# An attention block and a ternary feed-forward layer: a deeper pipeline while the weights are made

**Trace summary.** The page is one execution under the profiler, slowest core; times in us unless marked ns, Lnnn a source line. Parts: engine busy times, 40 slices in busy tenths (PEclk is TensorE's granted clock), DMA queues, the critical chain, the costliest instruction groups (busy, mean ns, idle before and its releaser), DMA issues.

```text
span 1332.4 us, 16441 instructions; the slowest of 8 cores (1324.8 to 1332.4 us)
## 1 busy us (share of the span) xinstructions
PE 1138.4 (85%) x5868; PEld 546.8 (41%) x5868; DVE 535.8 (40%) x926; ACT 385.1 (29%) x657; POOL 76.3 (6%) x138
## 2 busy tenths in 40 slices
PE   0265546667998999999999999999999999999997
PEld 0232224333444444444444444444444444444443
DVE  3476765666434341434243424332333243322221
ACT  3444636664113320332023202320232024201300
POOL 1000100000010001000100010001000100000000
PEclk9998759999999999999999999999999999999999
DMA  9843573231153016101710161017101720141001
GB/s 260 266 118 111 158 193 108 79 112 64 64 164 89 17 64 191 47 17 64 189 48 17 64 174 64 16 64 171 67 17 63 155 82 17 48 126 63 1 32 48
DMA packets 66801, 123.66 MB, mean 93 GB/s; under 512 B 38017, under 2 KB 39041, under 8 KB 66706
## 3 DMA queue, kind: packets, MB, share of 16 engines
q1 hardware_dynamic: 49778, 65.55, 18.6%
q0 software_dynamic: 16944, 57.06, 12.1%
HBM read 72.69 MB, written 41.94 MB: 86 GB/s over the span
## 4 chain that ended last, share of the span: by engine, by line
PE 81%; issue 5%; DVE 4%; ACT 4%; DMA 3%; SPq 3%; ACTq 0%; DVEq 0%; POOL 0%; POOLq 0%
PE bank L834 33%; PE bank L849 32%; PE bank L776 8%; DMA xn2T<-xn_d 2%; DVE tern L642 1%; PE bank L819 1%; PE bank L867 1%; ACT w L452 1%; PE bank L753 1%; PE bank L807 1%; ACT xnT L370 1%; PE bank L762 1%; DVE tern L636 1%; PE bank L778 1%; SPq L275 1%
## 5 line engine op out<-in xcount | busy, mean ns | idle before, releaser
L834 PE MATMUL bank<-xn2T,w 128*128 128x512 bf16 x2048 | 463.0, 381 | 7.2 <-DMA xn2T<-xn_d 7.2
L849 PE MATMUL bank<-w,r 128*128 128x512 fp8e4 x2048 | 446.1, 379 | 0.0
L464 ACT ACTIVATE r<-bank 128x512 bf16<-128x512 f32 x256 | 152.8, 597 | 636.6 <-PE bank L834 636.6
L849 PEld LDWEIGHTS bank<-w,r 128*128 128x128 bf16 x2048 | 200.3, 98 | 240.5
L834 PEld LDWEIGHTS bank<-xn2T,w 128*128 128x128 bf16 x2048 | 199.0, 98 | 237.0 <-issue 13.2
L648 DVE TENSOR_TENSOR r<-r 128x1024 bf16<-128x1024 bf16 x128 | 88.5, 692 | 331.1 <-ACT r L464 331.1
L654 DVE TENSOR_TENSOR bank<-bank,srow 128x512 f32<-128x512 f32 x64 | 44.7, 699 | 285.0 <-PE bank L849 285.0
L776 PE MATMUL bank<-wod,xnT 128*128 128x512 bf16 x512 | 124.4, 387 | 9.1 <-DVE carry L546 7.1
L807 PE MATMUL bank<-ident,tern 128*128 128x128 bf16 x256 | 28.3, 281 | 86.5 <-DVE tern L642 85.1
L776 PEld LDWEIGHTS bank<-wod,xnT 128*128 128x128 bf16 x512 | 50.0, 99 | 71.2 <-issue 15.4
L819 PE MATMUL bank<-dg,tern 128*128 128x128 bf16 x256 | 36.9, 232 | 45.3 <-ACT w L452 38.3
(11 more groups left out here) (83 smaller groups left out, 662.4 us busy)
## 6 DMA issues: line engine op xcount, KB each, us to landing
x_d<-xa POOLq DMA_DIRECT2D x32, 512.0 KB, 2.9
xf<-x_d SPq DMA_DIRECT2D x32, 512.0 KB, 3.5
y_out<-xf POOLq DMA_DIRECT2D x32, 512.0 KB, 3.0
xa<-x_in POOLq DMA_DIRECT2D x28, 512.0 KB, 7.7
xf<-wfc SPq DMA_DIRECT2D x20, 512.0 KB, 3.5
xn_d<-xn POOLq DMA_DIRECT2D x32, 256.0 KB, 2.4
wu_w<-wproj SPq DMA_DIRECT2D x12, 512.0 KB, 12.8
wu_w<-wfc SPq DMA_DIRECT2D x12, 512.0 KB, 4.3
```

The source lines that it names most:

```text
L464: sc.activation(out=r2[:, hc], in_=pF[(HCH * i + hc) % 3][:], func=AF.Relu).then_inc(a_relu, 1)
L834: last = te.matmul(pF[n % 3][:], w1[:, hc, dc], xn2T[:, dc], start=(dc == 0), stop=(dc == DCH - 1))
L849: last = te.matmul(pO[n % 2][:], r2[:, hc, P * (s % 4):P * (s % 4) + P], w2[:, 4 * half:4 * half + 4, hc], start=(hc == 0), stop=(hc == HC ...
```

**Timings so far.**

| | before |
|---|---|
| time, median of 3 runs (range) | 1333.4 us (1332.31 to 1374.53) |
| profiled execution: time; span of its slowest core | 1333.92 us; 1332.4 us |
| busy share: TensorE, VectorE, ScalarE | 85%, 40%, 29% |
| instructions of TensorE, VectorE, ScalarE | 5868, 926, 657 |
| DMA traffic | 123.66 MB, mean 93 GB/s |

**Computes.**

```python
def attn(x):
    delta = sigmoid(x @ W_t.T + b_t) * 0.99 + 0.01
    Bu = x @ W_b.T + b_b                       # 16 states
    h = scan(exp(A * delta), Bu)               # h[s] = a[s] * h[s-1] + Bu[s]
    return (h @ W_c.T + b_c + x * D) @ W_o.T + b_o

def bitlinear(x, w):
    scale = clip(mean(abs(w), axis=1), 1e-5, None)
    return x @ (clip(round(w / scale), -1, 1) * scale).T

def ffn(x):
    r = relu(bitlinear(x, w_fc) + gate * (x @ v.T @ fast_b.T @ u.T))
    return bitlinear(r * r, w_proj)

x = x + attn(layernorm(x))
x = x + ffn(layernorm(x))
```

**Change tried.** While the weights are made, TensorE now takes unit u - 1 and ScalarE evicts unit u - 2 in the step in which VectorE rounds unit u. `w_fc` units alternate between two pairs of banks, and each half of a unit has its own signal. The first layer of tile 0 runs seven units behind in place of four. `W_o` times `W_c` is made in four parts over steps 12 to 15. The pieces of the attention get new numbers, 0 to 33 in place of 0 to 28, and for the later tiles piece n is put at chunk n; before, two pieces lay on every three chunks. The loads of the first 11 units stand ahead of `W_o`, and the last eight units use five buffers, two of them those of `x`. `srow` is copied after the last squares of tile 0. The diff, cut to its core:

```diff
@@ shared constants and maps @@
-LAG = 4
-LEAD0 = 26
+LAG = 7
+LEAD0 = 22
...
-    return (u - (NU - 8)) % 3
+    return (0, 1, 2, 11, 12)[(u - (NU - 8)) % 5]
...
-        if u == NPJ:
-            return NPJ
-        return NPJ + 2 * (u - 1 - NPJ) + half + 1
+        if u < NPJ + 2:
+            return NPJ - 1 + half
+        return NPJ + 2 * (u - 2 - NPJ) + half + 1
+    def fold_bank(u, half):
+        return pO[half] if u % 2 == 0 else pY[half]
...
-        return u if u < 13 else u - 3 if 16 <= u < NPJ else -1
+        return u + 4 if u < 12 else u - 1 if u >= 17 else -1
...
-        if i == 0:
-            return unit_no - LEAD0
-        return unit_no // 3 * 2 + unit_no % 3 if unit_no % 3 < 2 else -1
+        return unit_no - LEAD0 if i == 0 else unit_no
@@ SyncE and GpSimd: loads @@
+            elif SLOT[u] >= 11:
+                sy.wait_ge(a_n2, SLOT[u] - 8)
+                sy.wait_ge(d_x1s[SLOT[u] - 9], 16)
...
+        for u in range(4):
+            load_unit(u)
...
-        for u in range(4):
-            load_unit(u)
...
-        for u in range(4, 8):
+        for u in range(4, 11):
             load_unit(u)
...
-        for u in range(8, NU):
+        for u in range(11, NU):
             load_unit(u)
-            if u == NPJ + 9:
+            if u == NPJ + 12:
                 load_xn2T(0)
...
+                if s == 6:
+                    g.wait_ge(v_tn, NU)
@@ ScalarE @@
             if pos == 6:
+                rstd1(b)
+            if pos == 7:
                 evict1(2 * a + 1)
-                rstd1(b)
-            if pos == 9:
+            if pos == 10:
                 scan_in(a)
-            if pos == 10:
+            if pos == 12:
                 decay(a)
-            if pos == 11:
                 evict1(2 * b)
-            if pos == 12:
+            if pos == 14:
                 evict1(2 * b + 1)
-            if pos == 15:
+            if pos == 16:
                 scan_in(b)
-            if pos == 16:
+            if pos == 18:
                 decay(b)
-            if pos == 19:
+            if pos == 23:
                 rstd2(a)
-            if pos == 21:
+            if pos == 26:
                 norm2(2 * a)
-            if pos == 22:
+            if pos == 27:
                 norm2(2 * a + 1)
-            if pos == 25:
+            if pos == 29:
                 rstd2(b)
-            if pos == 27:
+            if pos == 32:
                 norm2(2 * b)
-            if pos == 28:
+            if pos == 33:
                 norm2(2 * b + 1)
...
         def evict_w(u):
-            sc.wait_ge(p_wt, u + 1)
...
+                sc.wait_ge(p_wt, u + 1)
...
+                    sc.wait_ge(p_wt, NPJ + 2 * (u - NPJ) + half + 1)
...
-                                  in_=pO[half][:].rearrange("p (c t) -> p c t", t=P),
+                                  in_=fold_bank(u, half)[:].rearrange("p (c t) -> p c t", t=P),
...
+        attention(1, 0)
...
         for u in range(NU):
-            if u >= NPJ + LAG:
-                relu(0, u - NPJ - LAG)
-            if u:
-                evict_w(u - 1)
+            if u >= 2:
+                evict_w(u - 2)
+            attention(first_pos(u), 0)
...
-            attention(first_pos(u), 0)
-            attention(place(0, u - NPJ - LAG), 1)
+            c = u - NPJ - LAG
+            attention(place(0, c), 1)
+            if c >= 1:
+                relu(0, c - 1)
+        evict_w(NU - 2)
+        relu(0, HCH - LAG - 1)
@@ VectorE @@
             if pos == 0:
                 stats1(a)
-            if pos == 2:
+            if pos == 3:
                 norm1(a)
-            if pos == 4:
+            if pos == 5:
                 stats1(b)
-            if pos == 7:
+            if pos == 8:
                 norm1(b)
-            if pos == 9:
+            if pos == 11:
                 sigmoid(a)
-            if pos == 11:
+            if pos == 14:
                 scan(a)
-            if 14 <= pos < 18:
-                residual(4 * a + pos - 14)
-            if pos == 15:
+            if pos == 17:
                 sigmoid(b)
-            if pos == 18:
+            if 18 <= pos < 22:
+                residual(4 * a + pos - 18)
+            if pos == 20:
                 scan(b)
+            if pos == 22:
                 stats2(a)
-            if pos == 20:
+            if pos == 25:
                 shift2(a)
-            if 20 <= pos < 24:
-                residual(4 * b + pos - 20)
-            if pos == 24:
+            if 24 <= pos < 28:
+                residual(4 * b + pos - 24)
+            if pos == 28:
                 stats2(b)
-            if pos == 26:
+            if pos == 31:
                 shift2(b)
         def ternary(u):
...
-                ve.wait_ge(p_wt, u - 1)
+                ve.wait_ge(p_wt, u - 1 if u < NPJ + 2 else NPJ + 2 * (u - NPJ - 1))
...
-            ve.tensor_scalar(out=GT[0:NS, 512 * j:512 * j + 512], in0=pY[j % 2][0:NS, :],
+            ve.tensor_scalar(out=GT[0:NS, 512 * j:512 * j + 512], in0=pG[j % 4][0:NS, :],
...
-        ve.wait_ge(d_c, 64)
-        ve.tensor_scalar(out=A01[:], in0=A_s[:], scalar1=DELTA_MIN, scalar2=None, op0=ALU.mult)
-        ve.tensor_scalar(out=A99[:], in0=A_s[:], scalar1=DELTA_SCALE, scalar2=None, op0=ALU.mult)
-        ve.tensor_scalar(out=nbt[:], in0=bt_s[:], scalar1=-1.0, scalar2=None,
-                         op0=ALU.mult).then_inc(v_c, 1)
+        attention(0, 0)
+        attention(3, 0)
         for u in range(NU):
+            if u == 3:
+                ve.wait_ge(d_c, 64)
+                ve.tensor_scalar(out=A01[:], in0=A_s[:], scalar1=DELTA_MIN, scalar2=None,
+                                 op0=ALU.mult)
+                ve.tensor_scalar(out=A99[:], in0=A_s[:], scalar1=DELTA_SCALE, scalar2=None,
+                                 op0=ALU.mult)
+                ve.tensor_scalar(out=nbt[:], in0=bt_s[:], scalar1=-1.0, scalar2=None,
+                                 op0=ALU.mult).then_inc(v_c, 1)
...
-            attention(place(0, u - NPJ - LAG), 1)
+            c = u - NPJ - LAG
+            attention(place(0, c), 1)
...
-            if u == 13 or u == 14:
-                for dc in range(4 * (u - 13), 4 * (u - 13) + 4):
-                    wo_by_d(dc)
+            if 12 <= u < 16:
+                wo_by_d(2 * (u - 12))
+                wo_by_d(2 * (u - 12) + 1)
...
+            if u == 16:
                 wo_by_wc(1)
...
-            if u >= NPJ + LAG and (u - NPJ - LAG) % 2:
-                square(0, (u - NPJ - LAG) // 2)
+            if c >= 3 and c % 2:
+                square(0, (c - 3) // 2)
...
-        ve.wait_ge(p_wt, NU)
+        for hc in range(HCH - LAG, HCH):
+            if hc % 2:
+                square(0, hc // 2 - 1)
+            attention(place(0, hc), 1)
+        square(0, HCH // 2 - 1)
...
-        for hc in range(HCH - LAG, HCH):
-            if hc % 2:
-                square(0, hc // 2)
-            attention(place(0, hc), 1)
@@ TensorE @@
             if pos == 4:
                 transpose1(2 * a)
-            if pos == 5:
+            if pos == 6:
                 transpose1(2 * a + 1)
-            if pos == 8:
+            if pos == 9:
                 scan_in(a)
-            if pos == 10:
+            if pos == 11:
                 transpose1(2 * b)
-            if pos == 11:
+            if pos == 13:
                 transpose1(2 * b + 1)
-            if 13 <= pos < 17:
-                attention_out(4 * a + pos - 13)
-            if pos == 14:
+            if pos == 15:
                 scan_in(b)
-            if 19 <= pos < 23:
-                attention_out(4 * b + pos - 19)
+            if 16 <= pos < 20:
+                attention_out(4 * a + pos - 16)
+            if 22 <= pos < 26:
+                attention_out(4 * b + pos - 22)
...
-                        out = pO[half][:, k * P:k * P + P]
+                        out = fold_bank(u, half)[:, k * P:k * P + P]
...
-                last.then_inc(p_wt, 1)
+                    last.then_inc(p_wt, 1)
...
-        for u in range(NU):
-            if u >= NPJ + LAG:
-                ffn1(0, u - NPJ - LAG)
+        for u in range(NU + 1):
+            if u:
+                weights(u - 1)
+            c = u - NPJ - LAG
+            if 0 <= c < HCH - LAG:
+                ffn1(0, c)
...
-            attention(place(0, u - NPJ - LAG), 1)
-            weights(u)
-            if u == 13:
-                te.wait_ge(d_wo, 16)
-                te.wait_ge(d_wce, 16)
-                for half in range(2):
-                    for dc in range(DCH):
-                        last = te.matmul(pY[half][:], wce_s[:, dc],
-                                         wo_s[:, dc, 512 * half:512 * half + 512],
-                                         start=(dc == 0), stop=(dc == DCH - 1))
+            attention(place(0, c) if u < NU else -1, 1)
+            if 12 <= u < 16:
+                half, part = divmod(u - 12, 2)
+                if u == 12:
+                    te.wait_ge(d_wo, 16)
```

(23 more changed lines are left out.)

**Effect.** The kernel now needs 2.6% less time.

| | before | after |
|---|---|---|
| time, median (range) | 1332.86 us (1332.08 to 1374.53) | 1298.13 us (1297.46 to 1300.4) |
| profiled execution: time; span of its slowest core | 1333.92; 1332.4 us | 1298.54; 1297.0 us |
| busy share: TensorE, VectorE, ScalarE | 85%, 40%, 29% | 88%, 41%, 30% |
| instructions of TensorE, VectorE, ScalarE | 5868, 926, 657 | 5868, 926, 657 |

The change made the kernel faster: the ratio is 0.9744, with a 95% interval from 0.9725 to 0.9763, so 34.2 us or 2.6%. The three engines execute as many instructions as before; what differs is their order.

The account below looks back on a forecast made before the run. Until about 330 us, hand-overs between VectorE, TensorE and ScalarE were taken to bound the kernel. From 1333.4 us, 43 us came off for the weights and 22 us net were added for later tiles: 1312 us, range 1286 to 1336 us.

Parts of the forecast that it names:

- 43 us won while the weights are made: Making of the weights: 30 us off in the w_proj part and 13 us off in the w_fc part.
- 22 us lost in the later tiles: Six later tiles: 44 us of new waits, less most of 19.3 us of transpose waits and some slack; 22 us net.
- the `w_fc` part: Making of the w_fc weights: four banks remove most of 38.3 us of eviction waits, but new limits leave 13 us off.
- ScalarE would become the limit: In the w_fc part: ScalarE becomes the limit once four banks remove most of the eviction wait; part of the 13 us.
- the wait for the eviction: In the w_fc part: TensorE waited 38.3 us for evictions, and four banks remove most of it.
- `srow` now waits for the last squares: In the w_fc part: srow waits for the last squares, a cost within the 13 us, given no size of its own.
- `w_proj` part: VectorE's idle quarter, some 8 us in each of four stretches; with earlier loads and W_o W_c in quarters, 30 us off.
- The earlier loads: In the w_proj part: counted as a gain within the 30 us, with no size of their own.
- two pieces of each tile: Later tiles, attention pieces 19 and 25: TensorE waits about 2.2 us each for a residual behind the newest chunk's square.
- The gross price: Six later tiles: about 2.2 us twice a tile, plus 3 us at pieces 4, 13 and 18; 44 us.
- 22 us of old waits: Later tiles: most of 19.3 us of transposes waiting for evictions, and some slack, come back against the 44 us.
- The rival: Six tiles lose 44 us in full, weights give back only 15 us: 1362 us; chance of slower 0.03.

**Why the prediction was right in direction and range, and where its terms were wrong.**

The prediction was 1312 us, between 1286 and 1336 us; the kernel took 1298.13 us. It gave 0.59 to a time within 2% of the old one and 0.38 to a gain of more than 2%, which is what came (2.6%). It summed 43 us won while the weights are made and 22 us lost in the later tiles. The traces give 60.3 and 24.9 us.

**The main cause: ScalarE and VectorE no longer wait for the newest chunk ahead of work that TensorE needs.** With nothing changed in the old kernel but the order of two calls (ScalarE evicts a `w_fc` unit before it does the relu of the step, and VectorE squares one pair of chunks later), the time fell from 1331.4 to 1291.57 us. The stretch in which the `w_fc` units and the first layer of tile 0 are done fell from 132.2 to 92.1 us; the whole change has 91.9 us there. That is 40 of the 60 us won, and more than the 34.2 us that remained in the end. (The two moves were made together; what each gives alone is not shown.) Before, one step was a ring. The timeline of the kernel before (start, duration, engine, line; in brackets the idle time ahead and what ended it):

```profile
246.41 0.60 ACT L464 ACTIVATE r<-bank 128x512 bf16<-128x512 f32 x1 [1.54 <-PE bank L834]
246.91 1.08 ACT L452 ACTIVATE w<-bank 128x512 bf16<-128x512 f32 x2
...
247.64 0.22 PE L819 MATMUL bank<-dg,tern 128*128 128x128 bf16 x1 [1.33 <-ACT w L452]
```

ScalarE waited 1.54 us for the first-layer chunk, did its relu (L464), and only then evicted the unit whose fold had ended over 2 us before (L452); TensorE's next fold (L819) waited 1.33 us for the first half of that eviction. Chunk, relu, eviction and fold followed one another, 4.15 us a step. After the change the chain has TensorE's chunks (L863) at a steady distance:

```profile
199.34 1.73 PE bank L863 x8
201.96 1.73 PE bank L863 x8
204.58 1.73 PE bank L863 x8
```

A step is 2.62 us: 1.73 us of chunk and 0.89 us of fold, with no wait between.

**The mis-sized term was the `w_fc` part: 13 us forecast, 40.3 us measured.** The moved relu and square stand in the diff, but the prediction gave them no term of its sum. It held that ScalarE would become the limit. It does not: its eviction runs under TensorE's chunk, and TensorE was busy 31.90 us of 33. The prediction also credited four banks with removing the wait for the eviction. Back on one pair the changed kernel took 1297.75 us, the same; and the four banks alone, on the old kernel, gave 19.5 us and moved the wait to VectorE, whose rounding then stood behind a square that waited for the relu. That `srow` now waits for the last squares was rightly foreseen, but costs only 2.1 us.

**The `w_proj` part was forecast at 30 us and gave 20.0.** Two of its pieces were shown: without the shift by a step the changed kernel took 1310.06 us (11.9 us more), and with `W_o` times `W_c` in one block 1305.63 us (7.5 us more; the first layer starts 7.4 us later by the median of the cores). The earlier loads were counted as a gain and seem to bring little: the ninth unit was rounded at 64.2 us in both traces, since the scale of its group needs the twelfth unit, and that one still comes behind `W_o`. In the kernel after, VectorE stands 14.36 us for it:

```profile
61.52 0.16 DVE L635 TENSOR_REDUCE atot<-asum 128x1 f32<-128x4 f32 x1 [14.36 <-ACT junk L453]
```

This is argued from the trace. The load order was not tried by itself, nor were the lag of seven and the five buffers.

**The later tiles lost 24.9 us, and 22 us was the forecast; the mechanism was the one named.** The prediction said that at two pieces of each tile TensorE would wait about 2.2 us for a residual behind the square of the chunk just finished. The timeline of the kernel after shows one such place:

```profile
411.65 0.38 PE L863 MATMUL bank<-xn2T,w 128*128 128x512 bf16 x1
412.13 0.60 ACT L477 ACTIVATE r<-bank 128x512 bf16<-128x512 f32 x1 [3.07 <-PE bank L863]
412.83 0.69 DVE L667 TENSOR_TENSOR r<-r 128x1024 bf16<-128x1024 bf16 x1 [6.05 <-ACT r L477]
...
413.51 1.28 DVE L569 TENSOR_TENSOR xa<-bank,xa 128x512 f32<-128x512 f32 x2
...
414.34 1.89 PE L805 MATMUL bank<-wod,xnT 128*128 128x512 bf16 x8 [2.31 <-DVE xa L569]
```

TensorE ends its chunk (L863); ScalarE does the relu (L477), VectorE the square (L667), and then the residuals (L569), whose input had been ready, and TensorE's product (L805) starts after 2.31 us of idle. The Trainium skill, page "TensorE: Matmul & The Clock Gate", section "Architectural detail: the array is 16× 32×32, not 1× 128×128", says that ScalarE and VectorE work strictly first in, first out; the trace agrees, as the residuals start only after the square. With the attention piece put ahead of the square, and nothing else, the changed kernel fell to 1245.91 us and TensorE's idle time in the later tiles from 52.4 to 12.5 us. The gross price was right too: 44 us of waits forecast for six tiles, 41.9 us in the trace (30.5 us for residuals, 11.4 us of transposes). The net came out right partly by luck. The prediction set 22 us of old waits against the 44; the ones that went are 29.9 us (22.8 us of transposes waiting for an eviction, 7.1 us for the scan), so that with 2.1 us for `srow` idle time rose by only 14.1 us. The other 10.8 us of the 24.9 are busy time, which it had not foreseen. By an estimate from the clock records some 7 of them are matmuls at the lower clock (four stretches more than before, each of 3.4 us at half the clock); where the rest comes from the traces do not say.

The rival, that the later tiles lose 44 us in full while the weights give back only 15, failed in both halves: 24.9 us were lost and 60.3 given back, since in the `w_fc` part TensorE stood only 5.9 us for anything.

**What to carry to other kernels.**

Where an engine works through one list in order, look at which item it waits for last, and put work that another engine is waiting for ahead of work that has to wait for that engine's newest result: here this was worth 40 us in one loop, for two moved calls, and 52 us in another, for one. Try the order before more buffers: a second pair of banks on the old order only moved the wait, and on the new order it was worth nothing. And when a change renumbers a schedule for one part of a kernel, read the part that shares the numbers: its loss took back two fifths of the gain.

**What the runs showed that was not expected.**

TensorE's clock fell after some of the short waits. Three windows of the kernel after, around one such place (the columns after the engines are the clock, the DMA share and GB/s):

```profile
525.80:529.60 3.80, 3.80 (x17) 1.53 (x17) 0.00 (x0) 0.61 (x2) 0.00 (x0) 1.00 0.00 0
529.60:531.80 2.20, 0.01 (x1) 0.00 (x0) 1.40 (x3) 0.60 (x1) 0.00 (x0) 1.00 0.00 0
531.80:535.20 3.40, 3.36 (x10) 1.38 (x11) 1.14 (x2) 0.00 (x0) 0.53 (x1) 0.60 0.40 154
```

The engine ran at a full clock (1.00, 2.4 GHz), stood nearly all of 2.2 us, and the next 3.4 us were granted 0.60 in the mean, most of it at 1.2 GHz (0.50 from 532.5 us on); the chain has eight matmuls there at 2.98 us in place of 1.73. The later tiles of this kernel have five such falls, from 392.5, 532.5, 672.4, 812.4 and 972.8 us, each behind one of their twelve waits of 2.2 to 2.3 us. Not every such wait brought it: the one shown above, at 412 us, was followed by eight matmuls in 1.89 us, as usual behind a wait. Nor does it take several waits in a row. The kernel before has one fall in its later tiles, behind a single wait of 2.48 us for the load of `xn2T` that ended at 403.8 us; from 328 us to that wait TensorE had been busy without a break:

```profile
404.90:408.30 3.40, 3.40 (x10) 1.20 (x9) 0.80 (x3) 0.60 (x1) 0.00 (x0) 0.51 0.92 375
```

What decides which wait brings a fall is not shown. The Trainium skill, page "TensorE: Matmul & The Clock Gate", section "What's actually happening", has a clock gate that goes by how busy the array has lately been; the trace agrees in so far as each fall follows idle time. With the waits gone (the attention piece ahead of the square) the stretch ran at 1.00 again.

Taking the square out of the way removed more than the new wait: 39.9 us of idle time, though the wait for residuals in the trace was only 30.5 us. Most of the rest are waits of the transposes, for normalized rows and for the eviction of the transpose before: they fell from 11.4 to 3.0 us with nothing else moved, so they hung on the same order.
